# One change to a masked-attention and graph-sum kernel: order of the set-up, the engine of one subtraction, and the place of one load

## What was changed

In the set-up, group 0's inverse norms are taken before the first casts on GpSimd, and the first casts, cast 1 and the other inverse norms are placed anew; the squares of groups 2 and 3 come earlier on DVE, and only the first two of eight parts of uT are made ahead of the score loop. The other six are turned and split two at a time in the first three pairs, and the high and low parts of xaug come at pairs 0, 4, 7 and 10 in place of 0, 2, 4 and 6. The norms q are turned in pair 1, in another PSUM bank. The low part of x1 is subtracted on DVE (at pair 14) in place of GpSimd, with the normalising steps on ACT drawn together one pair earlier. The load of the residual rows waits for the step that reads the ones before, and stands between the second and the third transpose of the next block's mask.

```diff
-        q_turned = psum[0:NT, 7, 0:P]
+        q_turned = psum[0:NT, 4, 0:P]
+        XAUG_AT = (0, 4, 7, 10)
...
             def load_xres(b):
+                sp.wait_ge(chain, 6 * b - 3)
                 sp.dma_start(rows_in_twos(xres[:, :, :]), x_v[b]).then_inc(xres_in, 16)
...
                 if b + 1 < NB:
-                    load_mask(b + 1)
+                    load_mask(b + 1, range(MP // 2))
+                load_xres(b)
+                if b + 1 < NB:
+                    load_mask(b + 1, range(MP // 2, MP))
                 store_x1(b - 1)
-                load_xres(b)
...
-            pool.wait_ge(x_in[1], 16)
+            inverse_norms(0)
             cast_first(0)
             cast_first(1)
-            inverse_norms(0)
+            inverse_norms(1)
             cast_first(2)
-            cast(1)
-            inverse_norms(1)
             inverse_norms(2)
             inverse_norms(3)
-            for k in range(2, 2 * MP + 2):
+            for k in range(1, 2 * MP + 2):
                 cast(k)
...
-                pool.wait_ge(x1_hi, b + 1)
-                nc.gpsimd.tensor_tensor(x1p[:, :, 1, :], x1[:, :, :], x1p[:, :, 0, :],
-                                        ALU.subtract).then_inc(x1_split, 1)
...
-            for g in range(UG // 2):
-                uT_hi_part(g)
+            uT_hi_part(0)
+            uT_hi_part(1)
...
                 exp_pair(0, m)
-                if m % 2 == 0 and m < 2 * NC:
-                    xaug_hi(m // 2)
-                if m in (1, 2):
-                    uT_hi_part(UG // 2 + 2 * m - 2)
-                    uT_hi_part(UG // 2 + 2 * m - 1)
-                if m > 0:
+                if m in XAUG_AT:
+                    xaug_hi(XAUG_AT.index(m))
+                if m == 1:
+                    split_hi(0, 0)
+                if m < LAG:
+                    uT_hi_part(2 * m + 2)
+                    uT_hi_part(2 * m + 3)
+                if m > 1:
                     split_hi(0, m - 1)
...
-                    if m in (11, 12, 13, 14):
-                        normalise(b - 1, [m - 11])
-                    if m == 15:
+                    if m in (11, 12, 13):
+                        normalise(b - 1, {11: [0, 1], 12: [2], 13: [3]}[m])
+                    if m == 14:
                         split_x1_hi(b - 1)
...
             sum_squares(1)
+            sum_squares(2)
             clamp(1)
-            sum_squares(2)
             unit_rows(0)
+            sum_squares(3)
             clamp(2)
-            sum_squares(3)
             clamp(3)
             partition_extremes()
+            uT_lo_part(0)
+            extremes()
             unit_rows(1)
-            extremes()
-            uT_lo_part(0)
             scales()
             uT_lo_part(1)
-            unit_rows(2)
-            uT_lo_part(2)
-            small = dve.value_load(flag[0:1, 0:1], min_val=0, max_val=1)
-            uT_lo_part(3)
             dve.wait_ge(rn_done, NC)
             nc.vector.reciprocal(q[:, :], rn[:, :]).then_inc(norms, 1)
+            unit_rows(2)
+            small = dve.value_load(flag[0:1, 0:1], min_val=0, max_val=1)
             unit_rows(3)
...
+            def split_x1_lo(b):
+                dve.wait_ge(x1_hi, b + 1)
+                dst = x1_parts(b)
+                nc.vector.tensor_tensor(dst[:, :, 1, :], x1[:, :, :], dst[:, :, 0, :], ALU.subtract).then_inc(x1_split, 1)
...
                     mask_pair(0, m)
-                    if m % 2 == 0 and m < 2 * NC:
-                        xaug_lo(m // 2)
-                    if m in (1, 2):
-                        uT_lo_part(UG // 2 + 2 * m - 2)
-                        uT_lo_part(UG // 2 + 2 * m - 1)
-                    if m > 0:
+                    if not tiny and m == 0:
+                        move_norms()
+                    if m == 1:
+                        split_lo(0, 0)
+                    if m < LAG:
+                        uT_lo_part(2 * m + 2)
+                        uT_lo_part(2 * m + 3)
+                    if m in XAUG_AT:
+                        xaug_lo(XAUG_AT.index(m))
+                    if m > 1:
                         split_lo(0, m - 1)
...
+                        if m == 14:
+                            split_x1_lo(b - 1)
...
             turn_unit_rows(0)
-            turn_unit_rows(1)
             pe.wait_ge(ext_step, 3)
             nc.tensor.transpose(ext_turn, ext[:, :], ident[:, :]).then_inc(ext_turned, 1)
-            turn_unit_rows(2)
+            turn_unit_rows(1)
             pe.wait_ge(ext_spread, 1)
             nc.tensor.transpose(rows_turn, ext_rows[:, :], ident[0:NT, 0:NT]).then_inc(rows_turned, 1)
-            turn_unit_rows(3)
...
                 scores(0, m)
-                if m in (1, 2):
-                    turn_unit_rows(UG // 2 + 2 * m - 2)
-                    if m == 2:
-                        pe.wait_ge(q_moved, 1)
-                    turn_unit_rows(UG // 2 + 2 * m - 1)
-                if m == 0:
+                if m == 1:
                     pe.wait_ge(norms, 1)
-                    pe.wait_ge(uT_lo, 4)
                     nc.tensor.transpose(q_turned, q[:, :], ident[:, :]).then_inc(q_filled, 1)
+                    pe.wait_ge(q_moved, 1)
+                if m < LAG:
+                    turn_unit_rows(2 * m + 2)
+                    turn_unit_rows(2 * m + 3)
```

More of the change, by code:

```diff
@@ L247, in _, with load_mask @@
             sp.dma_start(rows_in_twos(xres[:, :, :]), x_v[0]).then_inc(xres_in, 16)
-            def load_mask(b):
+            def load_mask(b, cs=range(MP)):
                 if b == NB - 2:
@@ L253, in load_mask @@
                     sp.wait_ge(x_lo, NC)
-                for c in range(MP):
+                for c in cs:
                     if b == 0 and c == 0:
@@ L574, in _, with move_norms @@
             sum_squares(1)
+            sum_squares(2)
             clamp(1)
-            sum_squares(2)
             unit_rows(0)
+            sum_squares(3)
             clamp(2)
-            sum_squares(3)
             clamp(3)
             partition_extremes()
+            uT_lo_part(0)
+            extremes()
             unit_rows(1)
-            extremes()
-            uT_lo_part(0)
             scales()
             uT_lo_part(1)
-            unit_rows(2)
-            uT_lo_part(2)
-            small = dve.value_load(flag[0:1, 0:1], min_val=0, max_val=1)
-            uT_lo_part(3)
             dve.wait_ge(rn_done, NC)
             nc.vector.reciprocal(q[:, :], rn[:, :]).then_inc(norms, 1)
+            unit_rows(2)
+            small = dve.value_load(flag[0:1, 0:1], min_val=0, max_val=1)
             unit_rows(3)
-            dve.wait_ge(q_filled, 1)
-            nc.vector.tensor_copy(q_T[:, :], q_turned).then_inc(q_moved, 1)
+            def move_norms():
+                dve.wait_ge(q_filled, 1)
+                nc.vector.tensor_copy(q_T[:, :], q_turned).then_inc(q_moved, 1)
             def add_small_term(b, m):
@@ L723, in layer @@
                 for m in range(NP):
+                    if tiny and m == 0:
+                        move_norms()
                     if tiny:
@@ L772, in _ @@
             row_shift(b)
-            dve.wait_ge(x1_hi, NB)
-            nc.vector.tensor_tensor(x1p_last[:, :, 1, :], x1[:, :, :], x1p_last[:, :, 0, :],
-                                    ALU.subtract).then_inc(x1_split, 1)
+            split_x1_lo(b)
             def normalise_rows(slot, ts):
```

## The program it belongs to

```python
norm2 = jnp.linalg.norm(x, axis=1, keepdims=True)
cos = beta[0] * (x @ x.T) / (norm2 @ norm2.T + 1e-07)
P = jax.nn.softmax(cos + (1.0 - adj) * -1000000000.0, axis=1)
x1 = _layernorm(x + P @ x)
out = _layernorm(x1 + adj @ (x1 @ weight))      # weight: 128 x 128
```

## Where the time went without the edit

| | before |
|---|---|
| median of 3 runs | 504.02 us (503.45 to 504.99) |
| profiled execution, its own time | 508.47 us |
| span of that execution | 506.7 us |
| PE busy | 467.8 us (92%) |
| DVE busy | 382.3 us (75%) |
| ACT busy | 315.2 us (62%) |
| GpSimd busy | 62.2 us (12%) |
| matmuls of the scores (L853 to L855) | 293.5 us |
| matmuls of the weighing (L876, L880) | 363.0 us |
| mean busy share of the DMA engines, 20 to 200 us | about 1.0 |

### Profiler output for the unedited kernel

How to read it: one execution, slowest core, us unless ns; L and a number is a source line. 1 busy time by engine, 2 the same in 40 slices (tenths; PEclk the granted TensorE clock), 3 DMA queues, 4 the chain that set the end, 5 groups by cost and what they waited for, 6 DMA issues and landing times.

```text
span 506.7 us, 8872 instructions
## 1 busy us (share of the span) xinstructions
PE 467.8 (92%) x3491; PEld 303.3 (60%) x3491; DVE 382.3 (75%) x630; ACT 315.2 (62%) x358; POOL 62.2 (12%) x71
## 2 busy tenths in 40 slices
PE   0749999999799999999989999999989999999994
PEld 0526676666467577677666666666664445544484
DVE  4797989999799999999999999999993022111253
ACT  4568888899589789978978987898882000000000
POOL 4310000111020110202102010210110000000011
PEclk9979999999999999999999999999999999999998
DMA  8999999999979969996995999690033100111111
GB/s 207 102 105 122 117 113 124 133 105 134 149 93 126 164 105 85 143 146 81 168 124 86 91 165 156 54 191 3 1 89 141 43 21 22 41 43 41 43 40 44
DMA packets 101690, 50.20 MB, mean 99 GB/s; under 512 B 69376, under 2 KB 98208, under 8 KB 101664
## 3 DMA queue, kind: packets, MB, share of 16 engines
q0 software_dynamic: 17952, 16.78, 39.7%
q1 hardware_dynamic: 83424, 33.05, 32.1%
q10 hardware_dynamic: 288, 0.07, 0.1%
HBM read 77.40 MB, written 22.82 MB: 198 GB/s over the span
## 4 chain that ended last, share of the span: by engine, by line
PE 60%; DMA 24%; DVE 7%; issue 3%; ACT 3%; SPq 1%; POOL 1%; POOLq 0%; ACTq 0%; DVEq 0%
PE psum L934 21%; DMA adj_bytes<-in_adj 15%; PE psum L876 13%; PE psum L880 7%; DMA adjT<-adj_bytes 6%; PE psum L855 6%; PE psum L854 6%; PE psum L853 6%; DVE el L646 3%; DVE E L638 2%; DMA xres<-in_x 2%; PE psum L944 1%; DMA adjT<-in_x 1%; ACT E L423 1%; ACT eh L432 1%
## 5 line engine op out<-in xcount | busy, mean ns | idle before, releaser
L876 PE MATMUL psum<-xaug,eh 128*128 128x257 f16 x1024 | 186.1, 276 | 17.2 <-DVE uT L535 7.1
L423 ACT ACTIVATE E<-psum,sc 128x1024 f32<-128x1024 f32 x128 | 154.1, 1204 | 53.2 <-PE psum L855 50.5
L880 PE MATMUL psum<-xaug,el 128*128 128x129 f16 x1024 | 176.9, 222 | 0.0
L638 DVE SCALAR_TENSOR_TENSOR E<-E,adjT 128x1024 f32<-128x1024 f32 x128 | 159.1, 1243 | 19.1 <-ACT E L423 16.5
L646 DVE SCALAR_TENSOR_TENSOR el<-E,eh 128x1024 f16<-128x1024 f32 x128 | 159.1, 1243 | 0.0
L432 ACT ACTIVATE eh<-E 128x1024 f16<-128x1024 f32 x128 | 134.0, 1047 | 6.6 <-DVE E L638 6.5
L876 PEld LDWEIGHTS psum<-xaug,eh 128*128 128x128 f16 x1024 | 99.7, 98 | 48.0 <-DVE h L684 8.5
L934 PE MATMUL psum<-adjT,uT 128*128 128x512 fp8e4 (+1 forms) x576 | 112.1, 356 | 0.0
L880 PEld LDWEIGHTS psum<-xaug,el 128*128 128x128 f16 x1024 | 100.8, 98 | 12.9 <-issue 0.2
L853 PE MATMUL psum<-uT 128*128 (+1 forms) x256 | 98.0, 383 | 0.0
L854 PE MATMUL psum<-uT 128*128 (+1 forms) x256 | 97.9, 383 | 0.0
(11 more groups left out here) (71 smaller groups left out, 162.9 us busy)
## 6 DMA issues: line engine op xcount, KB each, us to landing
adj_bytes<-in_adj POOLq DMA_DIRECT2D x31, 512.0 KB, 11.9
adjT<-in_x SPq DMA_DIRECT2D x4, 512.0 KB, 7.0
xres<-in_x SPq DMA_DIRECT2D x8, 256.0 KB, 7.7
q_row<-norms SPq DMA_DIRECT2D x8, 256.0 KB, 8.9
x_rows<-x SPq DMA_DIRECT2D x8, 256.0 KB, 3.5
E<-x_rows SPq DMA_DIRECT2D x8, 256.0 KB, 3.0
out<-E SPq DMA_DIRECT2D x16, 128.0 KB, 2.2
x_parts<-x1p SPq DMA_DIRECT2D x7, 256.0 KB, 6.9
```

Of the source, the lines that this page charges most:

```text
L423: nc.scalar.activation(E[:, m % RING, :, :], S[m % 2], ACT.Exp, bias=col(C_BB), scale=col(C_BS)).then_inc(e_done, 1)
L638: nc.vector.scalar_tensor_tensor(out=e, in0=e, scalar=EPRE, in1=mask_bytes(b, m), op0=ALU.mult, op1=ALU.min).then_inc(masked, 1)
L876: return nc.tensor.matmul(O[t][:, 0:XC], eh[:, s, a, cols], xaug[:, j, :], start=start, stop=stop)
L880: return nc.tensor.matmul(O[t][:, 0:D + 1], el[:, s, a, cols], xaug[:, j, 0:D + 1], start=False, stop=False)
```

## A guess before measuring

TensorE was taken to set the pace from 41 to 380 us, with DVE having little to spare. The sum 504.0 - 2 - 1.5 - 0.5 = 500.0 us led to a forecast of 500.3 us, range 496.5 to 504.5.

## Timing with the edit

Run time went down by 1.5%.

The changed kernel takes 497.41 us (median of 4 runs, 496.09 to 497.47) against 504.12 us (4 runs, 503.45 to 504.99): 0.9847 of the time before, 95% interval 0.9817 to 0.9878. That is 6.7 us less by the medians. The profiled executions lie further apart, 508.47 against 496.09 us of their own time; where trace and timed runs differ in size, the timed runs are used for the sums.

A forecast was written before the change was run, and what follows sets the result against it.

The forecast's parts named there:

- The set-up: Before the block loop: the first mask step moves forward as cast 1 frees DMA bandwidth; gain 2 us.
- The residual load: In one block DVE waits 3.4 us for xres; an earlier load removes it, half counted: 1.5 us.
- The subtract: x1's low part, each block: DVE gains 0.6 us work, loses about 1 us stretching; at most 0.5 us saved overall.
- The strongest way to the other side: Set-up: late cast 1 misses fifth mask step, TensorE starves 4 us; near 506 us; slower by over 0.3%: 0.12.

## Afterwards

### Why the prediction was right about the direction and too small

The main cause of the gain, and the cause of its being larger than forecast, is that GpSimd no longer subtracts the low part of x1 while DVE works. A kernel that already had the early residual load went from 503.69 to 499.84 us, 3.9 us less, when this subtract moved to DVE and ACT's normalising steps moved one pair earlier with it. The new set-up took it on to 497.41 us, 2.4 us, and the residual load alone, on the kernel before, gave 1.0 us (504.69 to 503.69). These three make 7.3 us from 504.69 us; the change itself measured 6.7 us from 504.12 us. Put back alone into the changed kernel, the subtract on GpSimd cost 1.9 us. So its share is 1.9 to 3.9 us by the order of steps, and even the smaller is about four times the forecast 0.5 us; by the smaller, the set-up's 2.4 us would be the larger part.

**The set-up, forecast at 2 us: near in size, wrong in its reason.** The forecast said that the gain is only what the first mask step moves forward, through free DMA bandwidth. With GpSimd's old set-up order put back into the changed kernel, the first mask step went from 20.23 to 24.05 us and the first weighing from 31.00 to 33.84 us, as that reason demands, but the time rose only from 497.41 to 498.06 us. In the traces the first read-out of a block came at 80.68 us before, 77.36 us with that order put back, and 76.15 us in the changed kernel: 3.3 of 4.5 us came with the order of the rows' work on DVE, ACT and TensorE alone.

What the forecast left out is where TensorE's slow stretch falls. Before, TensorE idled 7.07 us ahead of its first weighing, was granted 0.50 of its clock from 34 to 38 us, and had its short matmuls back (0.27 us) only at 39.53 us. That is some 4.9 us at half speed, by estimate 2.4 us lost. With only the rows reordered it idled earlier (4.13 us, until 25.52 us) and worked at 0.57 from 26 to 30 us, while DVE was busy all the time and set the pace; the weighing then started 0.7 us earlier than before, at 1.00. The 0.7 us and the 2.4 us make 3.1 of the 3.3 us. The changed kernel idled 4.74 us, worked slowly from 31.0 to 34.1 us and so lost about 1.5 us, which is why its weighing, 2.84 us earlier still, gained only 1.2 us. No run changes the clock alone, so this account is an estimate from the rows. The traces give the set-up 4.6 us and the timed runs 2.4 us; that difference stays open.

**The residual load, forecast at 1.5 us: near.** Alone it gave 1.0 us (ratio 0.9976, 0.9959 to 0.9994). The forecast counted half of the one 3.4 us wait in the trace (half would be 1.7, it wrote 1.5), because that execution was 4 us longer than the timed ones; such a discount was sound. Taken back from the changed kernel it cost nothing, 496.5 against 497.41 us; the trace had one wait for xres of 0.6 us, and no block was longer for it.

**The subtract, forecast at 0.5 us "at most ... since TensorE leads": the step that failed.** The stretching was seen, about 1 us in one DVE step per block, but it was taken for granted that TensorE's lead would absorb it. It does so in the middle of a block. In one block of the kernel before, GpSimd's subtract started 8.7 us ahead of the read-out that ends the block, a DVE step was stretched by 0.6 us, and the period stayed 42.56 us:

```profile
334.58 1.87 POOL L387 TENSOR_TENSOR x1p<-x,x1p 128x512 f16<-128x512 f32 x1 [13.31 <-ACT x1p L468]
...
335.70 1.83 DVE L638 SCALAR_TENSOR_TENSOR E<-E,adjT 128x1024 f32<-128x1024 f32 x1 [0.27 <-ACT E L423]
```

In four of the other six blocks GpSimd was held by the casts that it had to issue first, and its subtract started 3.3 to 4.5 us before the read-out, which frees the PSUM banks that TensorE needs for the next block. There the delay goes straight to TensorE. In the kernel with only the early load it shows as 1.43 us of idle time behind a mask step of 2.42 us, and as periods of 43.2 to 44.0 us in place of 42.57. All block periods together came to 299.08 us with the subtract on GpSimd and 294.94 us on DVE.

Put back alone into the changed kernel, with ACT's steps left one pair early, the subtract cost 1.9 us (499.29 us), and the periods came to 297.83 against 294.91 us, 2.9 us. That is less than in the other order, and the trace shows where: three subtracts in place of four fell into the last 2.2 to 3.5 us before a read-out, and the last one, which waits for ACT and not for a cast, started 8.4 us ahead of its read-out in place of 6.4 (last period 39.62 in place of 40.30 us). How the rest of the 3.9 us divides between the subtract and ACT's steps was not run.

That it is GpSimd's running beside DVE, and not those who wait for its result, is shown by spare work. Two subtracts of constants on GpSimd, at the old place, read by nobody and waited for by nobody, raised the time from 497.41 to 499.62 us, with neighbouring DVE steps of 1.86 and 1.60 us in place of 1.22. In all eight traces, from 60 to 390 us, a mask or low-part step takes over 1.3 us only where a GpSimd subtract runs beside it. The Trainium skill, "SBUF — State Buffer", section "Who interferes with whom", says that a DVE instruction with two SBUF inputs contends with a GpSimd instruction that reads SBUF, and calls the shared port pair an exclusive lock. The traces agree that such steps contend: the stretched ones read two SBUF tiles, and the mask step of 2.42 us is 1.20 us longer than usual beside a GpSimd subtract of 1.17 us. Others gained only 0.6 us, like the one at 335.70, beside a GpSimd step that had begun before them.

**The strongest way to the other side, 506 us through a late cast 1: it did not happen.** Cast 1 went out at 17.15 us instead of 11.97, and the fifth mask step, which needs the first piece from it, still waited for ACT's exp (2.36 us), not for its piece.

### What to carry to other kernels

When two engines slow each other, do not price the stretching by its mean against a mean slack: find where in the period the slow step falls and who waits for what comes right behind it. A small elementwise step on GpSimd, queued behind DMA issues that wait, runs at a moment that those waits choose; if DVE has 0.7 us for it at a fixed place, it may be cheaper there. A trace that is 4 us longer than the timed runs can hold a wait that the timed runs mostly do not pay.

### What had not been expected of the hardware

DVE did seven subtracts more, 0.69 us each, and was busy 2.8 us less. Its 256 mask and low-part steps took 6.4 us less, as they lost their stretching: the mean mask step fell from 1243 to 1219 ns, the mean low part from 1243 to 1217 ns. And a start of weighing 2.84 us later cost only 1.2 us at the first read-out, because TensorE's stretch at the low clock had then fallen ahead of the weighing (0.57 from 26 to 30 us), where DVE set the pace, and not into it: 0.28 against 0.40 us for the same matmul.
